# A ring of six slots in place of eight for the token tiles of a sparse expert layer, and another tensor to hold it

## The chip, the core and the metric

One core of one Trainium2 chip runs the whole program. The metric is the device time of one execution in microseconds (us); the time of a kernel is the median of its runs.

## The reference, cut to what matters

The program is a mixing block followed by a mixture of experts over 16,384 tokens of width 128. The change lies in the second part, which computes, for eight experts with a hidden width of 512 and the two best experts of each token:

```python
logits = xt @ Wr + br
probs = softmax(logits)
top_p, top_idx = top_k(probs, 2)
weights = top_p / top_p.sum(-1, keepdims=True)
xn = (xt - mean) * rsqrt(var + 1e-5)
xe = xn * ln_g[e] + ln_b[e]
h = gelu(xe @ W1[e] + b1[e])          # exact gelu, 512 wide
y = h @ W2[e] + b2[e]
out = xt + sum over the two chosen e of weights[e] * y[e]
```

The first part (layer norms, two einsums over pair tensors, a gate) produces the tokens `xt` and is touched by nothing here.

## The kernel before, in words

**Until about 467 us** the kernel computes the mixing block and routes the tokens: GpSimd scatters the rows of the SBUF tensor `rows` ([P, 64, 136] f32) to places in a DRAM table, `row_dram`, sorted by expert, each expert's part filled up to whole tiles of 256 tokens. A row holds 128 values of the token and eight of its own: the normalisation's factor and shift, two weights, the token's number and its place in the second table.

**From then on** it works through 140 tiles of 256 tokens, as two lists of `CUT` = 70 tiles each. List 1 computes one of the two experts of every token and stores the partial result, with the normalised token beside it (264 values a row), in the second table `row2_dram`; list 2 loads these, adds the other expert and stores to `out`. A tile is two halves of 128 tokens.

Every tile lives in a slot of a ring in SBUF, `Rw` (line 212): `RING` = 8 slots (line 28) of 2 x 264 values per partition. Tile n uses slot n mod `RING`. The ring is a view of the start of `rows`, whose own contents are finished by then. Another tensor, `B` ([P, 64, 64] f32, 4096 values a partition), has no more use at this point but for the values 3200 to 3712, the transposed halves `xTp`.

The order of the work is written out by `two_lists` (line 66). Each engine takes steps n = 0, 1, 2, ... and at each does its stages for tile n minus a lag, in a fixed order:

- **SP** (`load_tile`, lines 329 to 340): wait on `o_stored[u]`, the semaphore by which both stores of the tile that had slot u before have landed; read the tile's place from a table (line 339); issue the load (line 340; 136 KB in list 1, 264 KB in list 2); the landing is told on `r_loaded[u]`. Before the first tile of list 2, SP waits for all stores of list 1.
- **DVE** (lines 980 to 1011), step n: `norm` of tile n (line 986, two halves; list 1 only; it waits for `r_loaded`), `xT_low` of n-1 (line 991), `h_low` of n-2, half 0 of the hidden units (line 996), `mix` of n-3, half 0 of the tokens (line 1002), `h_low` of n-2 again, `mix` of n-3, half 1.
- **PE**, step n: transposes of tile n-1 (`xT`, line 1158; in list 1 they wait for `norm`, in list 2 for `r_loaded` itself), the first products of n-2 (`up`, lines 1182 to 1184), in the middle of them once per `RING` steps a read of `RING`+1 expert numbers into registers (`load_experts`, line 1166), and the second products of n-3 (`down`, lines 1193 to 1204).
- **ACT**: the copy of the transposes (line 598) and the two gelu passes per half (lines 605 and 608).
- **POOL** (`store_tile`, line 419): for each half of tile n-3, wait for its `mix` and issue one indirect store (line 428) that tells `o_stored[u]` when it lands.

The instructions of `RING` steps are the body of a hardware loop. The steps that don't fill a whole round at either end of a list are written out singly: with `RING` = 8 PE's and DVE's loops make 7 rounds in each list, with 6 they make 10.

```python
first, last = -(-(low + longest + depth) // RING), high // RING
single(low, first * RING)
with eng.Fori(first, last) as t:
    for u in range(RING):
        step(t * RING + u, u)
single(last * RING, high + longest)
```

Of the kernel before, what the change touches and what calls it, by code (L numbers as in the profile page):

```python
# [22 lines left out]
HALVES = 2  # L23
# [1 line left out]
CAP = N + TR  # L25
CT = CAP // TR

RING = 8

CUT = (N + (NE - 1) * (TR - 1)) // TR  # L30
TILES = LISTS * CUT
# [10 lines left out]
ROW2 = ROW + D  # L42
# [20 lines left out]
def two_lists(eng, stages, depth, before=None, always=None):  # L63

    longest = max(lag for lag, _ in stages)
    for second, low, high in ((0, 0, CUT), (1, CUT, TILES)):

        def step(n, u):
            if before:
                before(n, u, low)  # L70
            for lag, stage in stages:
                if not isinstance(n, int) or low <= n - lag < high or stage is always and n + 1 < high + longest:
                    stage(n - lag, (u - lag) % RING, second)

        def single(n0, n1):
            for n in range(n0, n1):
                step(n, n % RING)
# [9 lines that stand above are left out]
def build(nc, x, pp, cp, z_mask, ln_w, ln_b, lnc_w, lnc_b, gate_w, gate_b, lin_w, lin_b, eg_w, eg_b,  # L87
          as_w, as_b, Wr, br, ffn_g, ffn_b, W1, b1, W2, b2, out, g_dram, row_dram, row2_dram):
    with ExitStack() as ctx:
# [18 lines left out]
        rowsf = rows[:, :, :].rearrange("p j r -> p (j r)")  # L108
# [100 lines left out]
        Hf = ABf[:, 0:2 * H].rearrange("p (b h) -> p b h", b=HALVES)  # L209
        Hp = ABf[:, 4608:6656].bitcast(f16).rearrange("p (s r h) -> p s r h", s=4, r=2)  # L210
        Bf = B[:, :, :].rearrange("p j c -> p (j c)")
        Rw = rowsf[:, 0:RING * HALVES * ROW2].rearrange("p (s b r) -> p s b r", s=RING, b=HALVES)
        xTp = Bf[:, 3200:3712].bitcast(f16).rearrange("p (s r t) -> p s r t", s=2, r=2)

        ps = [ctx.enter_context(nc.psum_tensor(f"ps{i}", [P, 512], f32)) for i in range(8)]
# [11 lines left out]
        s = type("S", (), S)  # L227
# [1009 lines left out]
```

## Time and profile before

| | us |
|---|---|
| runs | 928.89, 930.78, 935.02 |
| median | 930.78 |
| the profiled execution | 930.78 |
| its span | 929.0 |

The span runs from the first to the last instruction that the profile shows; 1.8 us of the profiled execution lie around it. It is the execution that gave the median. PE is the tensor engine, PEld its weight loads, DVE the vector engine, ACT the scalar engine, POOL is GpSimd and SP (in the profile SPq, its queue) issues the loads. "Idle before <- X" in a line is the time for which the engine stood still before the instruction, and what released it; "<-issue" means that it waited for nothing that the profile shows.

### The profile page before, as it was taken

To read this page: it belongs to the slowest core of one execution; us is meant where nothing else is said; L and a number is where in the kernel's file an instruction comes from. 1 tells how busy PE (TensorE), PEld (TensorE's weight loads), DVE (VectorE), ACT (ScalarE), POOL (GpSimd) and SP (SyncE) were. 2 spreads that over 40 slices of the span, in tenths; PEclk is the share of its full clock that TensorE was granted. 3 is DMA by queue.
4 is the path that set the end of the run, shared out by engine and by line. 5 is a ranking of instruction groups with operands and counts; after the bars stand their busy time and mean duration, and the time that the engine had idled before them with its cause. 6 is when DMAs were issued, how large, how long until landed. Compare 5 with 4: busy or idle time off the path is not lost. (4 is left out here: it accounts for less than half of the span.)

```text
span 929.0 us, 23954 instructions
## 1 busy us (share of the span) xinstructions
PE 719.3 (77%) x7308; PEld 643.8 (69%) x7309; DVE 616.0 (66%) x1866; ACT 583.5 (63%) x1162; POOL 498.1 (54%) x539
## 2 busy tenths in 40 slices
PE   0777699547679537643269999999968999999994
PEld 0655589436569426541059999999957999999994
DVE  6555610356871368987558888988955777777773
ACT  2567762559833426523158878878846887878782
POOL 3656710000057760477726777667763766666674
PEclk9999999769889768776679999999998999999998
DMA  7887630458511376431524444434315444444440
GB/s 211 210 244 250 191 93 1 144 150 258 173 37 55 122 229 205 151 116 54 207 84 133 136 127 131 133 126 136 116 58 146 129 128 128 133 124 131 123 125 17
DMA packets 127294, 126.97 MB, mean 137 GB/s; under 512 B 22472, under 2 KB 95455, under 8 KB 127107
## 3 DMA queue, kind: packets, MB, share of 16 engines
q1 hardware_dynamic: 92914, 82.73, 30.9%
q0 software_dynamic: 15296, 34.64, 10.6%
q10 hardware_dynamic: 19024, 8.86, 3.4%
q8 instruction: 31, 0.51, 0.3%
q14 instruction: 29, 0.23, 0.1%
HBM read 79.48 MB, written 49.09 MB: 138 GB/s over the span
## 5 line engine op out<-in xcount | busy, mean ns | idle before, releaser
L996 DVE TENSOR_TENSOR AB<-AB 128x512 f16<-128x512 f32 x280 | 192.5, 687 | 43.8 <-ACT AB L608 42.8
L399 POOL DMA_INDIRECT row_dram<-rows,idx x128 | 127.0, 992 | 167.2 <-DVE rows L791 129.2
L605 ACT ACTIVATE AB<-ps 128x512 f16<-128x512 f32 x280 | 168.2, 601 | 39.3 <-PE ps L1184 38.9
L428 POOL DMA_INDIRECT row_dram<-rows x140 | 151.8, 1085 | 76.6 <-issue 51.5
L428 POOL DMA_INDIRECT out<-rows x140 | 147.4, 1053 | 79.6 <-issue 49.1
L1201 PE MATMUL ps<-PPb,AB 128*128 x1120 | 185.2, 219 | 0.0
L1202 PE MATMUL ps<-PPb,AB 128*128 x1120 | 185.2, 219 | 0.0
L608 ACT ACTIVATE AB<-ps 128x512 f32<-128x512 f32 x280 | 169.1, 604 | 0.0
L1182 PE MATMUL ps<-B,PPb 128*128 128x256 f16 x560 | 154.5, 276 | 4.2 <-issue 4.1
L1183 PE MATMUL ps<-B,PPb 128*128 128x256 f16 x560 | 154.3, 275 | 0.0
L1184 PE MATMUL ps<-B,PPb 128*128 128x256 f16 x560 | 154.2, 275 | 0.0
L1204 PE MATMUL ps<-PPb,AB 128*128 x1120 | 153.9, 219 | 0.0
L1002 DVE SCALAR_TENSOR_TENSOR rows<-ps,rows 128x128 f32<-128x128 f32 x280 | 97.0, 347 | 42.9 <-PE ps L1204 42.5
L1202 PEld LDWEIGHTS ps<-PPb,AB 128*128 128x128 f16 x1120 | 109.6, 98 | 0.0
L1201 PEld LDWEIGHTS ps<-PPb,AB 128*128 128x128 f16 x1120 | 109.5, 98 | 0.0
L598 ACT ACTIVATE B<-ps 128x256 f16<-128x256 f32 x140 | 53.7, 384 | 80.9 <-PE ps L1158 80.7
L1204 PEld LDWEIGHTS ps<-PPb,AB 128*128 128x128 f16 x1120 | 86.1, 98 | 0.0
L1158 PE MATMUL ps<-ident,rows 128*128 128x128 f32 x280 | 56.4, 284 | 35.8 <-DVE rows L986 25.6
L1085 PE MATMUL ps<-AB,PPb 128*128 128x128 f32 x512 | 67.8, 275 | 1.2 <-DVE AB L698 1.2
L1182 PEld LDWEIGHTS ps<-B,PPb 128*128 x560 | 55.3, 99 | 14.5 <-issue 8.9
L991 DVE TENSOR_TENSOR B<-ps,B 128x256 f16<-128x256 f32 x140 | 57.9, 414 | 10.6 <-ACT B L598 10.6
L1045 PE MATMUL ps<-Wz,work 128*128 128x256 f32 x256 | 64.3, 396 | 0.7 <-ACT work L475 0.7
(214 smaller groups left out, 1332.0 us busy)
## 6 DMA issues: line engine op xcount, KB each, us to landing
rows<-row_dram SPq DMA_DIRECT2D x70, 264.0 KB
rows<-row_dram SPq DMA_DIRECT2D x70, 136.0 KB
rows<-in_x SPq DMA_DIRECT2D x32, 256.0 KB, 5.3
rows<-in_L_conv_protein_pair SPq DMA_DIRECT2D x16, 512.0 KB, 4.8
g_dram<-work ACTq DMA_DIRECT2D x32, 256.0 KB, 3.1
work<-g_dram SPq DMA_DIRECT2D x32, 256.0 KB, 3.9
ABT<-in_x SPq DMA_DIRECT2D x32, 256.0 KB, 4.2
ABT<-in_L_conv_protein_pair SPq DMA_DIRECT2D x16, 512.0 KB, 4.4
```

Source lines behind the costliest of these rows:

```text
L399: pool.indirect_dma_start(row_dram, bass.IndirectOffsetOnAxis(ap=idx[:, j:j + 1], axis=0), rows[:, j, :], None).then_inc(scattered[b], 16)
L428: pool.indirect_dma_start(out_rows if second else row2_dram, bass.IndirectOffsetOnAxis(ap=Rw[:, u, b, at:at + 1].bitcast(u32), axis=0), Rw ...
L605: act.activation(Hp[:, hs, 0, :], ps[HB[hs]][:, :], ACT.Gelu, scale=1.0 / SCALE)
L608: act.activation(Hf[:, q, :], ps[HB[hs]][:, :], ACT.Gelu, scale=1.0 / SCALE).then_inc(h_full[q], 1)
L996: dve.tensor_tensor(Hp[:, hs, 1, :], Hf[:, q, :], Hp[:, hs, 0, :], ALU.subtract).then_inc(h_parts[q], 1)
L1002: dve.scalar_tensor_tensor(Rw[:, u, b, 0:D], ps[4 + b][:, 0:D], Rw[:, u, b, w:w + 1], Rw[:, u, b, 0:D], ALU.mult, ALU.add).then_inc(y_done ...
L1182: pe.matmul(o, w(0), xTp[:, u % 2, 0, :], start=True, stop=False)
L1183: pe.matmul(o, w(0), xTp[:, u % 2, 1, :], start=False, stop=False)
L1184: i = pe.matmul(o, w(1), xTp[:, u % 2, 0, :], start=False, stop=True)
L1201: pe.matmul(ps[4 + b][:, 0:D], hk(0, b), w(0), start=False, stop=False)
L1202: pe.matmul(ps[4 + b][:, 0:D], hk(1, b), w(0), start=False, stop=False)
L1204: i = pe.matmul(ps[4 + b][:, 0:D], hk(0, b), w(1), start=False, stop=(k == HC - 1))
```

## The change

The ring gets six slots in place of eight, and it is laid into `B` in place of `rows`. Six slots take 3168 values a partition, so they end ahead of `xTp` at 3200.

```diff
-RING = 8
+RING = 6
...
-        Rw = rowsf[:, 0:RING * HALVES * ROW2].rearrange("p (s b r) -> p s b r", s=RING, b=HALVES)
+        Rw = Bf[:, 0:RING * HALVES * ROW2].rearrange("p (s b r) -> p s b r", s=RING, b=HALVES)
         xTp = Bf[:, 3200:3712].bitcast(f16).rearrange("p (s r t) -> p s r t", s=2, r=2)
```

With `RING`, everything that is counted by it changes: the slots and their two sets of semaphores, the loops' bodies and rounds, and the number of registers (nine to seven) that PE reads once a round. No wait is added, taken away or moved.

## Rows read from the trace of the kernel before

**Rows 1.** The page: the span.

```profile
span 929.0 us, 23954 instructions
```

**Rows 2.** Windows: busy us and count by engine, PE's granted clock, DMA share, GB/s.

```profile
core 0: us, PE busy (x) PEld busy (x) DVE busy (x) ACT busy (x) POOL busy (x), PEclk, DMA share, GB/s
...
60.00:80.00 20.00, 14.62 (x75) 11.21 (x73) 12.10 (x60) 15.15 (x24) 10.74 (x19) 1.00 0.76 236
...
340.00:360.00 20.00, 16.14 (x90) 14.28 (x90) 13.46 (x46) 11.42 (x37) 3.62 (x6) 0.71 0.57 175
...
480.00:690.00 210.00, 206.43 (x2741) 193.21 (x2739) 186.39 (x475) 166.62 (x339) 148.88 (x137) 1.00 0.39 124
...
705.00:915.00 210.00, 207.08 (x2741) 193.53 (x2738) 153.44 (x344) 168.33 (x343) 143.43 (x136) 1.00 0.42 122
```

**Rows 3.** Line 1002 alone (`mix`), first in list 1, then in list 2.

```profile
L1002 DVE SCALAR_TENSOR_TENSOR rows<-ps,rows x140: 342/348/353, 479.6 to 689.9; 128x128 f32<-128x128 f32 x140
...
L1002 DVE SCALAR_TENSOR_TENSOR rows<-ps,rows x140: 341/346/353, 706.3 to 917.5; 128x128 f32<-128x128 f32 x140
```

**Rows 4.** Waits of SP's queue: us in total, times, longest.

```profile
SPq L339 <- DMA out<-rows: 111.6, 59, 6.4
SPq L339 <- DMA row_dram<-rows: 91.6, 57, 6.6
```

**Rows 5.** Line 340 alone (the loads): who waited for it, us, times.

```profile
  DVE rows L986: 15.8, 3
```

**Rows 6.** Timeline: start us, us; SP and DVE, tile 0 loaded, slot 0 again, step 6.

```profile
467.56 0.68 SPq L340 DMA_DIRECT2D rows<-row_dram  x1
470.21 0.60 DVE L986 TENSOR_SCALAR rows<-rows 128x128 f32<-128x128 f32 x2 [14.62 <-DMA rows<-row_dram]
...
485.53 0.57 SPq L340 DMA_DIRECT2D rows<-row_dram  x1
486.71 0.59 DVE L986 TENSOR_SCALAR rows<-rows 128x128 f32<-128x128 f32 x2
```

**Rows 7.** Timeline of DVE in list 1: `mix`, `norm`, `mix`.

```profile
601.50 0.35 DVE L1002 SCALAR_TENSOR_TENSOR rows<-ps,rows 128x128 f32<-128x128 f32 x1 [0.24 <-PE ps L1204]
...
602.63 0.59 DVE L986 TENSOR_SCALAR rows<-rows 128x128 f32<-128x128 f32 x2
...
604.49 0.35 DVE L1002 SCALAR_TENSOR_TENSOR rows<-ps,rows 128x128 f32<-128x128 f32 x1 [0.24 <-PE ps L1204]
```

**Rows 8.** Timeline of POOL: the two stores of a tile, and one late store.

```profile
605.68 0.98 POOL L428 DMA_INDIRECT row_dram<-rows  x1 [0.57 <-issue]
606.97 1.13 POOL L428 DMA_INDIRECT row_dram<-rows  x1 [0.31 <-issue]
...
654.66 0.98 POOL L428 DMA_INDIRECT row_dram<-rows  x1 [2.31 <-DVE rows L1002]
```

**Rows 9.** Timeline of SP: the loads issued after those stores.

```profile
607.86 0.55 SPq L340 DMA_DIRECT2D rows<-row_dram  x1
...
610.41 0.54 SPq L340 DMA_DIRECT2D rows<-row_dram  x1
```

**Rows 10.** Timeline of list 2: SP's loads, PE's first transposes of a step, `mix`.

```profile
695.82 0.38 SPq L340 DMA_DIRECT2D rows<-row_dram  x1
...
698.63 0.69 PE L1158 MATMUL ps<-ident,rows 128*128 128x128 f32 x2 [8.98 <-DMA rows<-row_dram]
...
785.62 0.39 PE L1158 MATMUL ps<-ident,rows 128*128 128x128 f32 x2
...
785.76 0.35 DVE L1002 SCALAR_TENSOR_TENSOR rows<-ps,rows 128x128 f32<-128x128 f32 x1 [0.24 <-PE ps L1204]
...
788.75 0.35 DVE L1002 SCALAR_TENSOR_TENSOR rows<-ps,rows 128x128 f32<-128x128 f32 x1 [0.24 <-PE ps L1204]
...
792.42 0.34 SPq L340 DMA_DIRECT2D rows<-row_dram  x1
...
794.47 0.34 SPq L340 DMA_DIRECT2D rows<-row_dram  x1
```

**Rows 11.** Waits of PE's weight loads in list 1 (480 to 690 us).

```profile
PEld ps L1182 <- issue: 4.7, 9, 0.7
```

**Rows 12.** Timeline of DVE: `norm` of tile 69, the last.

```profile
678.60 0.83 DVE L986 TENSOR_SCALAR rows<-rows 128x128 f32<-128x128 f32 x2
```

## The prediction

> **What bounds the kernel now.** I read the page first: a span of 929.0 us [rows 1]. The changed ring is used in the tile stage alone, so the windows by stage come next. In 210 us of list 1 PE is busy for 206.43 and in 210 us of list 2 for 207.08, both at full clock; DVE is busy for 186 and 153, ACT and POOL for less [rows 2]. So PE sets the pace of both lists. The pace itself is in the rows of the `mix` line: list 1 runs from 479.6 to 689.9 us, list 2 from 706.3 to 917.5, so 210.3 and 211.2 us over 69 tiles, 3.05 and 3.06 us a tile [rows 3]. Two `mix` rows of neighbouring tiles stand 2.99 us apart [rows 7]: that is the undisturbed step, and what is over it comes once per round.
>
> Then SP's waits. SP waits for the stores before nearly every load, 57 times in list 1 and 59 times in list 2 [rows 4]: every load goes out as soon as its slot is free and no earlier. Yet nobody waits for the loads. Of the 70 `norm` pairs only three wait for a load, those at the very start [rows 5]. The ring is full and still deep enough. The question is how much of its depth is spare.
>
> **The life of a slot in list 1.** A load takes 2.65 us from issue to the `norm` that waits for it (467.56 to 470.21) [rows 6]. The `mix` of a tile comes three steps and 1.86 us behind its own `norm`: 1.86 is `norm` at 602.63 to `mix` at 604.49 of the same step [rows 7], and three steps are 8.97, together 10.83. The tile mixed at 604.49 is stored by the instructions at 605.68 and 606.97, the last ending at 608.10 [rows 7, 8]. The load at 607.86 goes out before that and so belongs to the slot of the tile mixed at 601.50; the one at 610.41 is this tile's [rows 9]. From the start of `mix` to the next load of the slot that makes 5.92 and 6.36 us; I take the mean, 6.14, with 5.92 and 6.66 as ends (the greater is one of list 2, below). With eight slots a slot comes round every 8 x 3.05 = 24.4 us. Of that 10.83 + 6.14 = 16.97 are used from `norm` to the next issue, and 7.4 remain for a load that needs 2.65: 4.8 us to spare. With six slots 18.3 - 16.97 = 1.3 us remain, and the load needs 2.65. The present pace can't be kept.
>
> **The pace with six slots, list 1.** When `norm` is late, the in-order queue of DVE carries it on: behind `norm` of tile n+3 stand `xT_low`, `h_low` and then `mix` of tile n, and the load for tile n+6 waits for the stores of that `mix`. So there is a closed chain of three tiles: load of n+3 lands, `norm` of n+3, `mix` of n, stores of n, load of n+6. It costs: load 2.65 [rows 6]; `norm` to `mix` 1.86, of which 0.24 was waiting for PE [rows 7]. PE will not be late any more, as it has worked ahead of the waiting DVE, so 1.62; `mix` to the next issue 6.14. The sum is 10.41 us for three tiles, 3.47 us a tile in place of 3.05. The loop of PE's register read hides in PE's new idle time, 0.48 us a step.
>
> Now the stretch. The first six loads go out as before. The load for tile 6 goes out when slot 0 is free, at 485.53, where now the one for tile 8 does, and lands at 488.2; `norm` of tile 6 stands at 486.71 now [rows 6], so it is 1.5 us late. From tile 6 to 69 there are 21 links of 10.41, 218.6 us: the last `norm` at 706.8 in place of 678.60 [rows 12], 28.2 us late. At the end of the list PE has nothing left to finish ahead of its last transposes and gains some 0.8 us back (an estimate: its work of a step began 1.3 us ahead of `norm`), so 27.4. POOL once pauses for 2.31 us in list 1 [rows 8]; the spare depth hides that now, and with none it costs most of it, 2. Together +29 us.
>
> **List 2.** There is no `norm`; PE waits for the load itself, in its transposes of tile n+2, and at the end of the same step stands `down` of tile n. So the chain is four tiles long: load of n+2 lands, PE's step, `mix` of n, stores, load of n+6. A load of 264 KB takes 2.81 (695.82 to 698.63); from the transposes to the `mix` at the end of the step 3.13 (785.62 to 788.75); from `mix` to the next issue 6.66 and 5.72 (785.76 to 792.42, 788.75 to 794.47), in turn with even and odd tiles, mean 6.19 [rows 10]. The sum is 12.13 us for four tiles, 3.03 a tile, just under today's 3.06. Had the even tiles always 6.66, they would run at 12.60 / 4 = 3.15. Two limits this near each other with scatter in both give more than either, and I take 3.12: +0.06 x 69 = 4 us. Below nothing it can't go, since PE's step stays.
>
> **The rounds.** PE stops once per round behind the register read and the loop's jump: 9 stops in list 1 cost 4.7 us, 0.52 each [rows 11]. With six steps a round there are 11 in a list in place of 9 and 8. In list 1 they vanish under the chain. In list 2 three more are 1.6 us; one us of it I count on top of the 4 (they overlap with the ring's waits). The seven registers in place of nine make the read no longer. The new place of the ring costs and gives nothing: first loads need all scatters landed, in `B` as in `rows`, the wait list is the same, and slots have the same size and form.
>
> **Sum.** 29 + 4 + 1 = 34 us on the profiled execution's 930.8, which is also the median: 965 us.
>
> Two ends for list 1: with 5.92 from `mix` to issue a link is 10.19, 214.0 us, 4.6 less; with 6.66 and the 1.86 of now it is 11.17, 234.6, 16.0 more. In list 2 the ends are 0 and (3.15 - 3.06) x 69 = 6 us, and 3 of rounds.
>
> At one place a rule of the Trainium skill bears on this. The second store of a tile took 1.13 us, the first 0.98, and beside the second DVE runs `h_low` [rows 8]. The page "SBUF — State Buffer", section "SBUF: two separate sides", says that DVE operations of some kinds and GpSimd lock each other out of a shared port for a whole instruction. By that rule a DVE with idle time would lock POOL out less often; if every second store then took 0.98, a link would be 0.15 shorter and the whole 21 x 0.15 = 3 us less. I keep 1.13, as `h_low` of the next step comes at about the same time behind a `mix` as now.
>
> **Rivals.**
> A. The ring binds harder, in both lists: `mix` to issue 6.66 for every tile, and links of 11.17 in list 1. For it: both come from rows. Against it: half of the pairs are shorter, and PE's wait of 0.24 should go. Time: 930.8 + 45 + 6 + 3 = 985, or about 975 to 980 with a part of it.
> B. The stores and loads go faster in the looser rhythm, and list 1 runs at 3.25. For it: three stages of DMA in a link, all with scatter. Against: even the shortest pair gives 10.19. Time: 930.8 + 0.2 x 63 + 4 = 947.
> C. PE's clock falls. In list 1 PE would be busy for 2.99 of 3.47 us, with a stop in every step. One stretch with PE at 16.14 of 20 us ran at a mean clock of 0.71, another with 14.62 at 1.00 [rows 2], so PE's busy time alone doesn't tell. At half clock a step of PE takes up to 5.98 us, 2.5 over the ring's pace; a tenth of 66 steps costs 16 us: 981. The Trainium skill has this as a rule: "TensorE: Matmul & The Clock Gate", section "HAM oscillation — how this bites in real kernels", where a PE that waits for DMA in each round falls back to the slow clock each time.
> D. The ring isn't the limit: my chain is wrong at one place, such as DVE's order, and only the rounds count. (2 + 3) x 0.52 = 2.6 us: 933. Against it stands the plain balance of a slot, 1.3 us left for 2.65.
> E. Faster. The stops of PE come from the length of the loop's body and of the register read, and with six steps and seven registers they go away altogether: 17 x 0.52 = 8.8 us less, 922. It wins only if the ring costs nothing, that is if a slot's life is under 6 x 2.99 = 17.9 us; by the rows it is 2.65 + 10.83 + 6.14 = 19.6.
> That the change doesn't do what it says I see no room for: SP waits for the slot before nearly every load today.
>
> **How the numbers follow.** Forecast as worked out, 955 to 972: 0.66. A 0.16, B 0.07, C 0.03, D 0.06, E 0.02. The range reaches from B to C and to the greater part of A: 947 to 984. A measurement of this kernel tells about 1% from no change, 9 us. Slower by over 1% are the forecast, A, B and C: 0.92; D and E (0.9% faster) are within 1%; of their 0.08 I give 0.07 to that and 0.01 to faster by over 1%, as E's gain is close to the bound.
>
> **What would show it.** In the profile after: the steps of list 1 some 3.47 us apart with nearly every `norm` waiting for a load, 63 or so of them, and some 0.4 us a tile of idle time of PE; list 2 at 3.1 with PE waiting for few loads; SP still waits for stores, but its waits shorter in list 2; full clock in both lists; before 467 us no difference. If `norm` waits for no load, or list 1 runs at 3.05, the chain is wrong; if list 2 grows by as much as list 1, the second chain is.

## The result and the profile after

| | us |
|---|---|
| the changed kernel: median of 4 runs | 979.82 (972.84 to 981.74) |
| the kernel before: median of 4 runs | 932.41 (928.89 to 935.02) |
| ratio | 1.0498, 95% interval 1.0433 to 1.0563 |
| profiled execution of the changed kernel | 973.23, span 971.3 |
| profiled execution of the kernel before | 930.78, span 929.0 |

The change makes the kernel 5.0% slower. Forecast were 965 us and a range of 947 to 984. (The kernel before ran a fourth time, in 934.05 us, so its median is 932.41 here.) All that follows compares the two profiled executions, 42.3 us of span apart; the median run of the changed kernel is 6.6 us longer than its profiled one, and no trace of it shows where.

First the `mix` line, list by list, as in [rows 3]:

```profile
L1002 DVE SCALAR_TENSOR_TENSOR B<-ps,B x140: 337/347/352, 477.4 to 718.9; 128x128 f32<-128x128 f32 x140
...
L1002 DVE SCALAR_TENSOR_TENSOR B<-ps,B x140: 343/348/353, 734.6 to 960.6; 128x128 f32<-128x128 f32 x140
```

List 1 takes 241.5 us over 69 tiles, 3.50 a tile, where it took 3.05; list 2 takes 226.0, 3.28 a tile, where it took 3.06. Then the timeline of SP, for the first load, the first that had to wait for a slot, and the first of list 2 [rows 6, 10]:

```profile
465.53 0.68 SPq L340 DMA_DIRECT2D B<-row_dram  x1
...
483.39 0.56 SPq L340 DMA_DIRECT2D B<-row_dram  x1
...
724.20 0.38 SPq L340 DMA_DIRECT2D B<-row_dram  x1
```

From the first load of list 1 to the first of list 2 it is 258.7 us in place of 228.3 (467.56 to 695.82): +30.4. From there to the end it is 247.1 in place of 233.2: +13.9. The stage ahead was 2.0 us shorter in this execution. 30.4 + 13.9 - 2.0 = 42.3.

The windows of the two lists show PE idle where it was not [rows 2]; the columns are as in the rows of before:

```profile
core 0: us, PE busy (x) PEld busy (x) DVE busy (x) ACT busy (x) POOL busy (x), PEclk, DMA share, GB/s
480.00:710.00 230.00, 210.11 (x2620) 184.57 (x2617) 175.92 (x458) 161.23 (x328) 134.50 (x131) 1.00 0.36 113
740.00:950.00 210.00, 196.45 (x2545) 180.53 (x2543) 143.49 (x320) 156.72 (x319) 135.80 (x128) 1.00 0.41 121
```

No engine is full, and the clock is full in both. Who waits is in line 340's own view: `norm` for 41 loads in place of three [rows 5], and now PE too.

```profile
  DVE B L986: 57.2, 41
  PEld ps L1158: 15.6, 13
```

One link of list 1 can be read from the timeline of DVE and SP:

```profile
603.24 0.54 SPq L340 DMA_DIRECT2D B<-row_dram  x1
...
605.70 0.65 DVE L986 TENSOR_SCALAR B<-B 128x128 f32<-128x128 f32 x2 [1.12 <-DMA B<-row_dram]
...
607.20 0.34 DVE L1002 SCALAR_TENSOR_TENSOR B<-ps,B 128x128 f32<-128x128 f32 x1
...
613.32 0.55 SPq L340 DMA_DIRECT2D B<-row_dram  x1
```

Load to `norm` 2.46, `norm` to `mix` 1.50, `mix` to the next load of its slot 6.12: 10.1 us. The forecast had 2.65 + 1.62 + 6.14 = 10.41. This link is one of the shorter ones. Averaged over the rows of the whole list the three pieces are 2.73, 1.67 and 6.11 us, 10.51 together. `norm` of tile 6 stands at 486.29 and that of tile 69 at 707.94, 21 links of 10.55 us:

```profile
486.29 0.81 DVE L986 TENSOR_SCALAR B<-B 128x128 f32<-128x128 f32 x2 [0.19 <-DMA B<-row_dram]
...
707.94 0.60 DVE L986 TENSOR_SCALAR B<-B 128x128 f32<-128x128 f32 x2 [0.99 <-DMA B<-row_dram]
```

Two things were not in the forecast. The first is PE's read of the expert numbers, line 1166 (min/median/max ns), in the kernel before and in the changed one:

```profile
L1166 PEldq TENSOR_LOAD <-work x19: 837/850/1050, 463.5 to 893.2; - x19
```

```profile
L1166 PEldq TENSOR_LOAD <-work x25: 1057/1397/1987, 461.5 to 941.4; - x25
```

Nine registers took 0.85 us; seven take 1.06 or some 1.85 us (1.71 to 1.99), by turns. The second is what PE's weight loads wait for in list 2 (738 to 951 us; total us, times, longest):

```profile
PEld ps L1182 <- issue: 11.8, 11, 1.7
PEld ps L1158 <- DMA B<-row_dram: 6.0, 11, 1.0
```

In the kernel before (720 to 915 us) the first of these was smaller and the second wasn't there:

```profile
PEld ps L1182 <- issue: 4.2, 8, 0.6
```

11.8 - 4.2 = 7.6 us of more and longer stops (11 of 1.07 us in place of 8 of 0.53) and 6.0 us of waiting for loads make 13.6 of the 13.9 us that list 2 lost.

### The profile page after: what moved, and what is told of

Read it like the earlier page. It is cut to its first block and busy times, and to the rows that moved or that the text cites. A ratio compares the mean times of both kernels' runs of the same rounds, so it can differ in the third digit from the quotient of the medians.

```text
span 971.3 us, 24094 instructions
## 1 busy us (share of the span) xinstructions
PE 737.7 (76%) x7308; PEld 644.9 (66%) x7309; DVE 613.6 (63%) x1866; ACT 583.6 (60%) x1162; POOL 490.6 (51%) x539
## 3 DMA queue, kind: packets, MB, share of 16 engines
q0 software_dynamic: 15296, 34.64, 10.1%
## 5 line engine op out<-in xcount | busy, mean ns | idle before, releaser
L428 POOL DMA_INDIRECT row_dram<-B x140 | 143.4, 1025 | 115.4 <-DVE B L1002 79.3
L428 POOL DMA_INDIRECT out<-B x140 | 148.8, 1063 | 92.8 <-DVE B L1002 47.3
L1002 DVE SCALAR_TENSOR_TENSOR B<-ps,B 128x128 f32<-128x128 f32 x280 | 97.2, 348 | 43.3 <-PE ps L1204 42.2
L1158 PE MATMUL ps<-ident,B 128*128 128x128 f32 x280 | 58.2, 290 | 46.4 <-DVE B L986 32.4
L986 DVE TENSOR_SCALAR B<-B 128x128 f32<-128x128 f32 x140 | 44.0, 368 | 57.9 <-DMA B<-row_dram 57.2
L1045 PE MATMUL ps<-Wz,work 128*128 128x256 f32 x256 | 66.7, 408 | 0.7 <-ACT work L475 0.7
```

What stands on the lines that cost most here:

```text
L428: pool.indirect_dma_start(out_rows if second else row2_dram, bass.IndirectOffsetOnAxis(ap=Rw[:, u, b, at:at + 1].bitcast(u32), axis=0), Rw ...
L1002: dve.scalar_tensor_tensor(Rw[:, u, b, 0:D], ps[4 + b][:, 0:D], Rw[:, u, b, w:w + 1], Rw[:, u, b, 0:D], ALU.mult, ALU.add).then_inc(y_done ...
```

## The experiments

Theory 1: depth does it, by chains of three tiles (list 1) and four tiles (list 2). Theory 2, for list 2: it is the reads of the registers. Rivals: the new place of the ring, or a loss per slot taken away whatever the chains. Times are medians, of two runs for depth five and the two kernels with a lighter PE, of one where it is said, and of four or more for the others; ratios are against the kernel before run on the same chip.

**Six slots in the old place.**

```diff
 # on the changed kernel
-        Rw = Bf[:, 0:RING * HALVES * ROW2].rearrange("p (s b r) -> p s b r", s=RING, b=HALVES)
+        Rw = rowsf[:, 0:RING * HALVES * ROW2].rearrange("p (s b r) -> p s b r", s=RING, b=HALVES)
```

> Six slots, but left in rows. Theory: the ring's place costs nothing, so this is the changed kernel again, 973 to 982 us, list 1 at about 3.5 us a tile and list 2 at about 3.27. Rival (the place costs something, by the new neighbour of the transposed halves): it stands several us under the changed kernel, 955 to 968.

977.75 us, ratio 1.0488 (1.0449 to 1.0527): the changed kernel again. The place costs nothing that can be told apart from zero.

```profile
L1002 DVE SCALAR_TENSOR_TENSOR rows<-ps,rows x140: 339/345/352, 484.4 to 728.9; 128x128 f32<-128x128 f32 x140
...
L1002 DVE SCALAR_TENSOR_TENSOR rows<-ps,rows x140: 342/348/352, 744.6 to 970.9; 128x128 f32<-128x128 f32 x140
```

The lists run at 3.54 and 3.28 us a tile. The profiled execution is a long one, 983.59 us: its first `mix` comes at 484.4, 7 us later than in the changed kernel's. So the stage ahead of the tiles alone can move a run by as much as the median and the profiled run of the changed kernel differ.

**Depth alone.** The rounds, the registers and the eight slots of the kernel before, and one more wait ahead of each load.

```diff
 # on the kernel before
                     sp.wait_ge(o_stored[u], (n // RING) * (16 * HALVES))
+                if not isinstance(n, int) or n >= DEPTH:
+                    v = (u - DEPTH) % RING
+                    sp.wait_ge(o_stored[v], (n // RING + (1 if u >= DEPTH else 0)) * (16 * HALVES))
```

With `DEPTH` = 6:

> Eight slots, rounds of eight steps and nine registers as before, but each load also waits for the stores of the tile six before it: depth alone. Theory: list 1 as in the changed kernel, from its first load to that of list 2 about 246 us (216 in the kernel before); in list 2 the ring nearly fits, about 3.1 us a tile in place of the 3.27 of the changed kernel, as the reads of registers stay at 0.85 us. Total 960 to 968. Rival (the depth alone makes list 2 as slow as in the changed kernel): 975 to 982, list 2 at 3.27.

971.19 us, ratio 1.0443 (1.0402 to 1.0484), between the two ranges. (The loads' rows have 258.3 us from the first load to that of list 2, and 228.3 in the kernel before; the 246 and 216 above are 12 short, and their difference of 30 stands.)

```profile
L1006 DVE SCALAR_TENSOR_TENSOR rows<-ps,rows x140: 335/345/352, 477.0 to 718.8; 128x128 f32<-128x128 f32 x140
...
L1006 DVE SCALAR_TENSOR_TENSOR rows<-ps,rows x140: 341/348/353, 735.7 to 957.8; 128x128 f32<-128x128 f32 x140
```

List 1 is 3.50 us a tile, the changed kernel's own: all of its loss is depth. List 2 is at 3.22, neither the 3.1 expected nor the 3.27 of the rival. Depth alone costs it 10.9 us over 69 tiles, where the changed kernel lost 14.8: most of its loss as well. PE's waits there (738 to 951 us):

```profile
PEld ps L1162 <- DMA rows<-row_dram: 8.8, 16, 1.0
PEld ps L1186 <- issue: 5.2, 8, 1.0
```

With short reads PE waits 8.8 us for loads, with long ones 6.0. Of the 7.6 us of longer stops about 3 only stand in for a wait that would have come anyway.

**Depth five and depth seven**, the same wait with `DEPTH` = 5 and 7:

> As the one before, with depth five. By the closed chain of the prediction list 1 has links of two tiles, 10.5 us, 5.2 us a tile, and list 2 links of three, 12.1 us, 4.05 a tile: +150 and +70 us, 1140 to 1160 in all. Rival (the time goes with the number of slots lost, not by chains): about +47 us more than at depth six, near 1010 to 1030.

1143.3 us, ratio 1.2282 (1.2189 to 1.2375), inside the 1140 to 1160. The rival's 1010 to 1030 is out. That the sum came out is partly luck, as two misses cancel:

```profile
L1006 DVE SCALAR_TENSOR_TENSOR rows<-ps,rows x140: 341/345/352, 477.5 to 818.4; 128x128 f32<-128x128 f32 x140
...
L1006 DVE SCALAR_TENSOR_TENSOR rows<-ps,rows x140: 343/347/353, 834.0 to 1136.4; 128x128 f32<-128x128 f32 x140
```

List 1 runs at 4.94 us a tile, links of two tiles of 9.9 us (10.5 expected): +131 us in place of +150. List 2 runs at 4.38, links of three of 13.1 (12.1 expected): +91 in place of +70. The windows show what lengthens this one:

```profile
core 0: us, PE busy (x) PEld busy (x) DVE busy (x) ACT busy (x) POOL busy (x), PEclk, DMA share, GB/s
480.00:800.00 320.00, 242.09 (x2542) 198.84 (x2539) 169.52 (x444) 157.47 (x319) 126.21 (x127) 0.90 0.25 80
840.00:1130.00 290.00, 229.81 (x2596) 206.13 (x2597) 147.52 (x325) 160.94 (x325) 133.89 (x131) 0.89 0.30 89
...
1100.00:1120.00 20.00, 15.22 (x196) 13.60 (x195) 11.30 (x25) 11.85 (x24) 9.00 (x9) 1.00 0.34 98
```

PE's clock was granted at 0.90 and 0.89 in the mean, so it spent about a fifth of each list at 1.2 GHz, half speed. PE's weight loads had stood there for up to 4.6 us at a time (for `norm`) and 4.2 us (for loads); in the changed kernel, where such waits are at most 2.1 and 1.0 us, the clock was 1.00 in both lists. PE's step is part of the chain of list 2: from the transposes to `mix` it takes 3.65 us in the mean there, and 3.18 in the tiles that saw no slow clock. In the last of these windows, at full clock, the links run from 11.5 to 12.6 us; before it they take 13.1 to 13.8. List 1 doesn't have that step in its chain and pays little (9.8 us for links without a slow spell, 10.1 for the others). This is the behaviour that the Trainium skill describes ("TensorE: Matmul & The Clock Gate", section "HAM oscillation — how this bites in real kernels"): a PE that waits for DMA in every round falls back to the slow clock again and again. The trace of depth five agrees with it (0.89), that of the changed kernel shows no such fall (1.00).

> Eight slots, each load also waits for the stores of the tile seven before it. By the balance of a slot seven leave 4.4 us for a load of 2.65 in list 1 and the chains would allow 2.6 us a tile in list 1 and 2.4 in list 2, under PE's 2.99: no change, 928 to 933. Rival (any depth taken away costs, as the scatter of loads and stores eats it): 936 to 950.

929.73 us against 930.17, ratio 0.9997 (0.9964 to 1.0031). One slot less costs nothing that can be measured, two cost 42 us, three 214. That is the shape of a balance with a threshold, as the life of a slot gave it, and not of a loss per slot.

**The reads of the registers, made long in the kernel before.**

```diff
 # on the kernel before
-        experts = work[0:1, 1408:1408 + EROWS].bitcast(i32)
+        experts = work[0:1, 1410:1410 + EROWS].bitcast(i32)
```

> The kernel before, with the table of expert numbers moved by two values (8 bytes), nothing else. Theory: PE's read of the registers lasts by the address at which it starts, 1.8 us where it is 8 over a multiple of 16 bytes, so all 17 reads in the lists go from 0.85 to about 1.8 us and each stops PE for about 1 us more: +13 to +18 us, 944 to 950. Rival (the length goes by the number of registers or by what PE waits for): reads at 0.85 us, 929 to 935.

956.86 us, ratio 1.0301 (1.0256 to 1.0346). The direction is as expected, the size nearly double.

```profile
L1166 PEldq TENSOR_LOAD <-work x19: 2171/2342/2505, 462.0 to 916.4; - x19
```

```profile
PEld ps L1182 <- issue: 16.7, 8, 2.1
```

The reads last 2.34 us in place of 0.85, and in list 1 each of 8 stops (480 to 690 us) is 2.1 us long in place of 0.52 [rows 11]. 17 reads that are 1.5 us longer make 25 us, the kernel lost 27 (956.86 against 929.60 beside it). Nothing but the address of a table moved. Two single runs with the table moved by one value and by four:

> The kernel before with the table of expert numbers moved by one value (4 bytes). If the length of the read goes by the alignment of its first byte, down to single values: at least the 2.3 us of a shift by two. If only the distance to the next multiple of 16 counts, about the same as with two or in between 0.85 and 2.3.

> The table moved by four values (16 bytes). In the changed kernel reads at 0 and at 16 over a multiple of 32 bytes took the same 1.06 us. So theory: 0.85 to 1.1 us, and the time of the kernel before within 4 us. Rival (a step at 32 bytes): 1.5 us or more and some 10 us more.

By one value: 956.13 us. By four: 926.44 us, where the kernel before had 929.09 to 930.15 beside it; one run can't say whether that is less.

```profile
L1166 PEldq TENSOR_LOAD <-work x19: 2169/2372/2591, 461.3 to 917.2; - x19
```

```profile
L1166 PEldq TENSOR_LOAD <-work x19: 836/848/1042, 460.8 to 888.9; - x19
```

So the length steps at 16 bytes: a start at a multiple of 16 is fast, at 4 or 8 over it slow. In the changed kernel a round's table starts 24 bytes behind the last one's, so every second read starts 8 over a multiple of 16, which is the turn seen above.

**The reads of the changed kernel, made even.** DVE copies the seven numbers of each round to a place of their own, ahead of the first tile.

```diff
 # on the changed kernel
+            dve.tensor_copy(apart3[:, :, 0:RING], experts[:, 0:RING * ROUNDS].rearrange("p (k w) -> p k w", w=RING))
+            dve.tensor_copy(apart3[:, 0:ROUNDS - 1, RING:RING + 1],
+                            experts[:, RING:RING * ROUNDS].rearrange("p (k w) -> p k w", w=RING)[:, :, 0:1]).then_inc(s.tbl_done, 1)
...
-                pe.reg_load(coming, experts[:, bass.ds(n, RING + 1)])
+                pe.reg_load(coming, apart[:, bass.ds(n // RING * 8, 7)])
```

> The changed kernel with the seven numbers of each round copied to a place of their own, 32 bytes apart, so that each read starts at a multiple of 32 bytes. Theory: all reads take 1.06 us, as every second one does in the changed kernel, and none 1.7 to 2.0; the time falls from about 978 to about that of eight slots at depth six with its reads of 0.85, 971 to 974. Rival (the short and long reads alternate for another reason than the address): every second read stays at 1.8 us and the time at 976 to 981.

970.84 us, ratio 1.0461 (1.0396 to 1.0525), just under what was expected. All reads are short now. List 1 stays at 3.49 us a tile, list 2 falls from 3.28 to 3.23:

```profile
L1174 PEldq TENSOR_LOAD <-work x25: 1054/1071/1372, 461.1 to 938.4; - x25
...
L1010 DVE SCALAR_TENSOR_TENSOR B<-ps,B x140: 336/344/352, 477.0 to 717.7; 128x128 f32<-128x128 f32 x140
...
L1010 DVE SCALAR_TENSOR_TENSOR B<-ps,B x140: 342/348/352, 733.7 to 956.9; 128x128 f32<-128x128 f32 x140
```

**One number a step**, in the kernel before (four registers in turn) and in the changed one (three):

```diff
-                pe.reg_load(coming, experts[:, bass.ds(n, RING + 1)])
+                pe.reg_load([coming[u % 4]], experts[:, bass.ds(n, 1)])
...
-                if u == RING - 1:
-                    load_experts(n + 1)
+                load_expert(n + 2, u + 2)
```

> The kernel before, but PE reads one expert number in each step into one of four registers in turn, in place of nine once a round. Theory: a read of one number takes about 0.3 us, PE's sequencer is that far ahead, so most of the stop of 0.5 us a round goes: 3 to 9 us less, 921 to 927. Rival (140 short reads stop PE more than 17 long ones, as the sequencer has nothing in hand): 935 to 960.

928.12 us, ratio 0.9978 (0.9952 to 1.0005): outside both ranges, not told apart from the kernel before, and no loss either. The 140 short reads take 0.30 us each, and PE's stops on line 1183 in list 1 fall from 4.7 us in 9 to 2.5 us in 7, whereas I had expected most of them to go.

```profile
L1166 PEldq TENSOR_LOAD <-work x140: 296/302/503, 470.9 to 906.7; - x140
```

```profile
PEld ps L1183 <- issue: 2.5, 7, 0.4
```

> The changed kernel with one expert number read in each step, three registers in turn: depth six with no long reads at all. Theory: list 1 stays at 3.5 us a tile, list 2 falls under the 3.21 of eight slots at depth six, to about 3.12: 962 to 968. Rival (list 2 is slow by the scatter of loads and stores alone): 3.2, 969 to 973.

970.35 us, ratio 1.0421 (1.0372 to 1.0471), list 1 at 3.45 and list 2 at 3.25:

```profile
L1002 DVE SCALAR_TENSOR_TENSOR B<-ps,B x140: 335/344/352, 484.2 to 722.3; 128x128 f32<-128x128 f32 x140
...
L1002 DVE SCALAR_TENSOR_TENSOR B<-ps,B x140: 341/346/353, 737.8 to 962.1; 128x128 f32<-128x128 f32 x140
```

The rival's time holds: with no long read left, list 2 is about as slow as depth six with reads of 0.85. Three ways to keep the reads short give 970.35, 970.84 and 971.19 us, against 977.75 and 979.82 with the long ones. Their intervals against the kernel before overlap with that of the changed kernel, so each alone would be weak; together the medians put 7 to 9 us of the 47 on the reads. The traces, taken from the first `mix` of list 1 to the last of list 2 and so without the stage ahead, put some 5 us on them: 477.9, 479.9 and 480.8 us with short reads, 483.2 and 486.5 with long ones.

**A lighter PE.** The first layer has four groups of three products a tile; the middle one of each three (the one with the low part of the transposes) is left out, at depth six and at full depth:

```diff
-                    pe.matmul(o, w(0), xTp[:, u % 2, 1, :], start=False, stop=False)
```

> Eight slots at depth six, with PE's middle product of every four in the first layer left out (the one with the low part of the transposes), 0.44 us a step less for PE. Theory: at depth six list 2 runs at 3.21 because a chain of 12.2 us for four tiles, with a scatter of 0.6 us in each, meets PE's step of 2.99 and what PE waits is never won back. With PE's step at 2.55 the chain alone decides: (2.75 + 0.05 + 2.75 + 6.3) / 4 = 2.96, and PE waits for nearly every load. List 1 doesn't have PE in its chain and stays at 3.4 to 3.5. Rival (list 2 is slowed by something else in its step, such as the gelus or POOL): it stays at 3.1 or more.

> The kernel before with the same product left out, the base for the one above: no ring limit. Theory: list 1 at about 2.75 (DVE's step), list 2 at about 2.6 to 2.75 (POOL and ACT), so that the lighter kernel loses more by depth six than the full one. Rival: both lists near 2.96, so that something other than the ring sets that pace.

966.03 us, ratio 1.0390 (1.0262 to 1.0518), and 918.23 us, ratio 0.9876 (0.9811 to 0.9941). At depth six list 1 stays at 3.46, as expected, but list 2 runs at 3.12 (2.96 expected; the rival said 3.1 or more). At full depth the lists run at 2.96 and 2.97, where 2.6 to 2.75 was expected; here too the rival's figure came.

```profile
L1006 DVE SCALAR_TENSOR_TENSOR rows<-ps,rows x140: 341/349/352, 732.3 to 947.8; 128x128 f32<-128x128 f32 x140
```

```profile
L1002 DVE SCALAR_TENSOR_TENSOR rows<-ps,rows x140: 339/349/353, 697.3 to 902.4; 128x128 f32<-128x128 f32 x140
...
PEld ps L1192 <- DVE rows L1002: 13.6, 42, 0.4
```

0.44 us less for PE in a step gives only 0.09. The last row (740 to 900 us) names what stands next: the first product of `down` waits for `mix` of the tile before, which still has to empty the same PSUM bank. Over some 54 tiles 13.6 us is 0.25 us a tile, the greater part of the 0.35 that the lighter step didn't bring. So the pace of 2.99 is PE's work and, it seems, just under it this ring of one bank; no run took the bank's wait away. At depth six the step from the transposes to `mix` took 3.02 us in the mean, where 2.75 had been put into the expectation, and with 2.74 for the load to land and 6.25 from `mix` to load that makes 3.00 a tile. As a test of the scatter the pair is therefore weak, since the lighter kernel has hardly any room either. It says this much: over its own floor depth six costs list 2 0.15 us a tile in the light kernel (3.12 against 2.97) and 0.16 in the full one (3.22 against 3.06).

## Why the prediction was right, and where it was not

The forecast's range held, and its greater term with its mechanism. But the measured 979.82 us lies outside the 955 to 972 that the prediction gave to its own working, and where it had put a part of rival A. The direction and the main cause were worked out; that the sum stayed in the range is owed to the rivals' room in it, as two smaller terms were wrong.

**The balance of a slot and the chain of list 1: right.** The term was 29 us and the trace has 30.4. A link measured 10.55 us where 10.41 was worked out, and its pieces were 2.73, 1.67 and 6.11 us where the sum had 2.65, 1.62 and 6.14. The 2 us for a pause of POOL are not to be seen by themselves; the 21 longer links are worth 3. Depth seven, where the balance leaves 4.4 us for a load of 2.65, cost nothing; depth five shortened the links to two tiles and gave 9.9 us for each. The count of waiting `norm`s was off, 41 in place of about 63; by the landing times in the trace 54 of the 64 from tile 6 on start within 0.15 us of the landing of their load. In part of the steps PE is the late one now (`mix` waits for it 31 times in list 1), as in this pair, where `mix` comes 3.3 us behind its `norm`:

```profile
608.32 0.59 DVE L986 TENSOR_SCALAR B<-B 128x128 f32<-128x128 f32 x2
...
611.64 0.35 DVE L1002 SCALAR_TENSOR_TENSOR B<-ps,B 128x128 f32<-128x128 f32 x1 [1.79 <-PE ps L1204]
```

That is beside one of the long reads, so "In list 1 they vanish under the chain" was not wholly so; but the list's pace was the same 3.50 with short reads at depth six.

**"The seven registers in place of nine make the read no longer": wrong.** They took 1.06 and about 1.85 us in place of 0.85. I counted registers and didn't ask where in memory a read starts, which the ring's size changes. The kernel that moved nothing but the table's address by 8 bytes lost 27 us.

**The term of list 2: too small.** Forecast were 4 us for the ring and 1 for the rounds, measured 13.9. I had 3.03 us a tile for the chain, 3.06 for today's pace and added 0.06 for scatter. Depth alone took list 2 to 3.22, 0.16 more than today and 11 us in all. Two things in this step failed.

The chain was read from two neighbouring pairs from `mix` to load, 6.66 and 5.72, taken to follow each other in turn with even and odd tiles. Over list 2 of the kernel before the pairs alternate only for stretches; their mean is 6.32 us and not 6.19, and the longest is 8.56, for tile 107 (POOL had stood still for 2.24 us just before its stores):

```profile
819.33 0.35 DVE L1002 SCALAR_TENSOR_TENSOR rows<-ps,rows 128x128 f32<-128x128 f32 x1 [0.24 <-PE ps L1204]
...
827.89 0.34 SPq L340 DMA_DIRECT2D rows<-row_dram  x1
```

At depth six the pieces of the chain are 2.76 us for the load to land, 3.22 for PE's step and 6.29 from `mix` to load, 12.27 or 3.07 a tile. The rest is the allowance for scatter, which was the greater miss. The four tiles take 12.9 us, 0.63 more than the pieces: that is how long a landed load lay, in the mean, until PE came to it. Only 16 of 62 transposes started within 0.1 us of their landing, and yet PE waited 8.8 us for 16 loads. With chain and PE's step this close, now the one and now the other is late, and PE, which works in order, doesn't win back what it waited. The prediction had written down 3.15 as the pace if every slow pair counted, 6 us, and put it into rival A; with the stops of the rounds on top that rival's list 2, 9 us, would have been nearer, though the pairs did not become 6.66 throughout as it said. That the scatter of loads and stores is the cause is argued from these rows; no run took the scatter away.

**Sum.** 29 + 5 = 34 was forecast for the profiled execution, 30.4 + 13.9 - 2.0 = 42.3 came. The median lies 5 us further off still.

**The rivals.** The clock stayed at full speed in both lists of the changed kernel, as forecast, and fell at depth five; with six slots in the old place one stretch of list 1 (660 to 680 us) had 0.93. The new place was free. Shorter stops through a smaller body, the faster rival, went the other way. By the rule of the Trainium skill on the shared port of DVE and POOL ("SBUF — State Buffer", section "SBUF: two separate sides") a DVE with more idle time would lock POOL out less often. The profile's page of the changed kernel has the stores of list 1 at 1025 ns in the mean, where that of before had 1085, and those of list 2 at 1063, where it had 1053. For list 1 the trace agrees in direction, by 0.06 us a store; for list 2, where DVE has more idle time too, it doesn't. The first two rows are of the kernel before:

```profile
L428 POOL DMA_INDIRECT row_dram<-rows x140 | 151.8, 1085 | 76.6 <-issue 51.5
L428 POOL DMA_INDIRECT out<-rows x140 | 147.4, 1053 | 79.6 <-issue 49.1
...
L428 POOL DMA_INDIRECT row_dram<-B x140 | 143.4, 1025 | 115.4 <-DVE B L1002 79.3
L428 POOL DMA_INDIRECT out<-B x140 | 148.8, 1063 | 92.8 <-DVE B L1002 47.3
```

## What to carry to other kernels

Before a ring is made smaller, add up the life of a slot: the load, the steps until the data is used up, the store until it has landed, and the reissue. Divide by the pace; if the quotient is over the number of slots, the new pace is the closed chain over the tiles that it spans. Where chain and engine come within a few per cent of each other, expect more than the greater of the two: here 3.07 and 3.06 gave 3.22. And take the chain's pieces from the whole list and not from one pair of rows. Look, too, for everything else that is counted by the ring's size: here it also set the address at which a register read starts.

## What the runs showed of the hardware

A read of several values from SBUF into PE's registers goes by where it starts (counted in bytes from the start of the tensor `work`). Nine values took 0.85 us from a multiple of 16 bytes (also from one that is no multiple of 32) and 2.34 to 2.37 us from 4 or 8 bytes over it. Seven values took 1.06 us from a multiple of 16 and some 1.85 from 8 bytes over it, and one value 0.30. That seven take longer than nine from the same kind of address is measured and not explained. The Trainium skill gives about 200 ns for each register, in bulk too, for the same instruction where it loads registers from HBM ("Runtime: NRT & Kernel Launch", section "Instruction fetch mechanics"). By that figure nine would take an estimated 1.8 us and seven 1.4. Here, from SBUF, the trace has less than that for an aligned start and more for the others.

That a ring can cost twice was new to me too. At depth five it first makes PE wait; the granted clock then comes down to 0.89 in the mean, and the links of list 2 take 13.1 us, where 12.1 were expected and 11.5 to 12.6 came in the stretch at full clock. That the waits bring the clock down is read from the two going together in these runs; no run kept the waits and held the clock.
